# A depthwise stage with keys ahead of queries, values written once to DRAM, and query rows that leave in two pieces

## The chip, the cores and the metric

One Trainium2 chip, one program on its 8 cores. The metric is the device time of the slowest core in microseconds. All cores compute the first three layers in full; of the last layer core k makes 12 of the 96 output rows.

## What is computed

The input x has 128 channels and 96 x 96 pixels, in f32. Four residual layers follow, each on a group-normalised x (32 groups of 4 channels). The change touches the first one alone:

```python
# layer 0: x = x + L0(gn(x))
qkv = conv_depthwise_3x3(x, qkv_w) + qkv_b          # 384 channels from 128, 3 per input channel
q, k, v = qkv.reshape(B, 3, C, H, W)                # 8 heads of 16
k_win, v_win = k[:, R, Cc], v[:, R, Cc]             # 8 x 8 keys of a dilated, strided neighbourhood
attn = softmax(einsum('bijnd,bipjqnd->bijnpq', q * 16 ** -0.5, k_win))
out = einsum('bijnpq,bipjqnd->bijnd', attn, v_win)
out = einsum('bchw,oc->bohw', out, proj_w) + proj_b
```

Layer 1 passes messages from row to row, down and up, with a 9-tap convolution. Layer 2 is a 3x3 convolution with bias. Layer 3 is a deformable convolution with attention on the channels. None of these three is changed.

## The kernel before

The windows share one parity of rows and columns, so keys and values are needed on a 48 x 48 grid alone, queries on all 96 x 96 pixels.

**Depthwise stage.** TensorE makes keys and values in six units (`depthwise(u, q)`, L1122 to L1150) of eight grid rows. A unit is 9 taps of twelve 32x32 products, which also make one chunk of four pixel rows of queries for the lower third of the image. Chunks 6 and 7 have no unit left: there the same function runs with `u=None`, four products a tap. The queries of the upper two thirds come from bands of 16 rows: ScalarE makes the first tap (`finish_band`), VectorE adds eight taps for bands 0 to 2 (`tap`), GpSimd the taps of band 3 (`late_tap`). ScalarE empties TensorE's results in an order written out by hand, `L0_ORDER`: "band", "k", "v" and "q" empty or finish, "kr" is a rounding of the keys, "round" one of the queries, "vt" sends transposed values, "load" loads a band, "root" is the square root for layer 1's scale, "job" and "wofs" empty transposed weights.

**Parts.** Keys and queries enter the scores as sums of three bf16 parts. ScalarE rounds part 0, GpSimd subtracts it (`k_rest`), ScalarE rounds part 1 (`k_round`), GpSimd makes part 2 (`k_split`); for queries the same with `q_round` and `q_split`. The parts are stacked on partitions, 16 for a head and slot, six slots: `Q_PARTS = (0, 0, 0, 1, 1, 2)`, `K_PARTS = (0, 1, 2, 0, 1, 0)`. As that changes partitions, the parts go out to DRAM (`kparts`, `qparts`) and come back in one transfer a slot (L464 and L474; L479 and L483). Before, GpSimd takes `k_rest` of unit i ahead of the last step of unit i-1, and touches no query before the last key. SyncE's queue holds all key transfers first, then row 0's queries, row 1's leaving, and values.

**Values** are transposed on TensorE to grid position by channel, evacuated by ScalarE (L883), and written twice to DRAM (L889), the second time shifted by `VSHIFT = 4` positions. So one read of 1088-byte runs gives a tile's two windows where they lie four columns apart.

**Attention stage.** 72 tiles of 8 x 16 pixels, twelve rows (tr) of six tiles (tc). A tile has two windows of 11 x 11 keys. The six lines of work of a tile: `scores` (L1194, needs all six query slots of its row and its mask), VectorE's maximum and subtraction (L1551, L1556), ScalarE's exponential (L933), transposes (L1206) emptied by ScalarE (L940), `weigh` (L1219, needs the values), normalising, a transpose (L1244), the projection (L1249) and the addition to x (L1575). TensorE runs scores two tiles ahead. A value buffer (four of them) comes free by `o_ready`, for which SyncE waits in `values_in`; between its value loads it handles the query rows. As a queue is in order, whatever stands behind a wait there waits too. A row's buffers alternate (tr % 2). The scores of row 0 also wait for all key slots and TensorE for `wofs`.

Of the kernel before, what the change touches and what calls it, by code (L numbers as in the profile page):

```python
# [16 lines left out]
ALU = mybir.AluOpType  # L17
# [47 lines left out]
VSHIFT = 4  # L65


def value_loads(n):


    tc = n % TC
    return 1 if window(2 * tc + 1) - window(2 * tc) in (0, VSHIFT) else 2
# [72 lines left out]
def build_program(nc, d, consts, first, qmask, kmask, xq, kparts, qparts, values, out):  # L145

    with ExitStack() as ctx:
# [177 lines left out]
        qkvw_ready wt_ps wt_ev wprep fs_scaled f_cut l1diag  # L325
        band_zero band_in0 band_in1 q_scaled gq_ps band_ready q_ready kv_ps k_ev v_ev qc_ps qc_ev
        km_in k_rest k_round k_split k_out0 k_out1 k_in q_round q_split q_out q_in0 q_in1 qm_in0 qm_in1 qr_in0 qr_in1
# [66 lines left out]
        def chunk_job(c, first):  # L394
# [5 lines left out]
        L0_ORDER = [("band", 0), ("k", 0), ("v", 0), ("q", 0), ("band", 1), ("kr", 0), ("k", 1), ("v", 1), ("q", 1),  # L400
# [4 lines left out]
                    ("round", (1, 1)), ("job", 0), ("job", 1), ("band", 3), ("q", 7), ("job", 2), ("job", 3), ("job", 4),  # L405
                    ("wofs", 0)]
# [18 lines left out]
        def _(sp):  # L425
# [51 lines left out]
            def queries_out(tr):  # L477
                sp.wait_ge(S["q_split"], 2 * tr + 2)
                sp.dma_start(qparts[tr % 2].rearrange("j c n -> c j n"), Qsp[tr % 2]).then_inc(S["q_out"], 16)  # L479

            def queries_slots(tr, lo, hi):
                for slot, part in enumerate(Q_PARTS[lo:hi], lo):
                    sp.dma_start(Qst[tr % 2][HD * slot:HD * (slot + 1)],  # L483
                                 qparts[tr % 2, part].rearrange("(h d) n -> d h n", d=HD)
                                 ).then_inc(S[f"q_in{tr % 2}"], 16)

            def x_in(tr):
                sp.dma_start(X[:, 8 * W * tr:8 * W * (tr + 1)], xf[:, 8 * W * tr:8 * W * (tr + 1)]
                             ).then_inc(S[f"x_back{tr % 2}"], 16)

            def queries_first(tr):
                sp.wait_ge(S["q_out"], 16 * (tr + 1))
                if tr < 2:

                    sp.wait_ge(S["kv_ps"], Q_FREE[tr])
                if tr >= 2:

                    sp.wait_ge(S["s_ready"], TC * (tr - 1))
                queries_slots(tr, 0, 3)
                if tr >= 2:  # L500
                    m = qmask[0:KR, ROWQ // 2 * tr:ROWQ // 2 * (tr + 1)]
                    sp.dma_start(Qstf[tr % 2][STACK:STACK + KR], m.unsqueeze(1).broadcast_to([KR, HEADS, ROWQ // 2])
                                 ).then_inc(S[f"qr_in{tr % 2}"], 16)

            def queries_in(tr):
                queries_first(tr)
                queries_slots(tr, 3, 6)
                x_in(tr)

            def values_in(n):  # L510
                if n >= VBUFS:

                    sp.wait_ge(S["o_ready"], n - VBUFS + 1)
                tr, tc = divmod(n, TC)
                r = window(tr)
                if tc == 0:

                    last = (r + KR - 1) // 8
                    for i in range(last + 1):
                        sp.wait_ge(S[f"vt_out{i}"], 16 * 2)  # L520
                pairs = values[VSHIFT:VSHIFT + KP * KP].rearrange("(r c) e n -> r c e n", c=KP)
                if value_loads(n) == 1:
                    c = window(2 * tc)
                    e = 1 if tc == TC - 1 else 2
                    sp.dma_start(VT[n % VBUFS][0:KEYS, 0:e].rearrange("p e h d -> p (e h d)"),
                                 pairs[r:r + KR, c:c + KC, 0:e].rearrange("r c e n -> r c (e n)")
                                 ).then_inc(S[f"vt_in{n % VBUFS}"], 16)
                else:
                    for e in range(2):
                        c = window(2 * tc + e)  # L530
                        sp.dma_start(VT[n % VBUFS][0:KEYS, e].rearrange("p h d -> p (h d)"),
                                     pairs[r:r + KR, c:c + KC, 0]).then_inc(S[f"vt_in{n % VBUFS}"], 16)
            queries_out(0)
            queries_in(0)
# [3 lines left out]
            for n in range(TILES0):  # L538
# [41 lines left out]
        def _(g):  # L580
# [18 lines left out]
            for i in range(6 + 1):  # L599
                if i < 6:  # L600
                    g.wait_ge(S["k_ev"], i + 1)
                    x = kf[i % 2]
                    nc.gpsimd.tensor_tensor(x, x, kpart[i % 2][0], ALU.subtract).then_inc(S["k_rest"], 1)
                if i >= 1:

                    g.wait_ge(S["k_round"], i)
                    p = kpart[(i - 1) % 2]
                    nc.gpsimd.tensor_tensor(p[2], kf[(i - 1) % 2], p[1], ALU.subtract).then_inc(S["k_split"], 1)


            g.drain()
# [16 lines left out]
            for tr in range(2):  # L628
                query_rest(tr, 0)
                query_rest(tr, 1)  # L630

                g.wait_ge(S["kv_ps"], Q_FREE[tr])
                load_masks(tr)
# [175 lines left out]
        def _(act):  # L809
# [52 lines left out]
            def query_round(tr, j):  # L862


                if j == 0:
# [4 lines left out]
                    if tr >= 2:  # L870
                        act.wait_ge(S["q_out"], 16 * (tr - 1))
                else:
                    act.wait_ge(S["q_split"], 2 * tr + 1)
                nc.scalar.activation(Qsp[tr % 2][:, j].rearrange("p (u a b) -> p u a b", a=8, b=8),
# [3 lines left out]
            def values_out(i):  # L878
# [8 lines left out]
                for e in range(2):  # L887
                    at = VSHIFT + VB * i - VSHIFT * e
                    act.dma_start(values[at:at + VB, e].rearrange("(j p) n -> p j n", j=4),  # L889
                                  vS[i].rearrange("p j h d -> p j (h d)")).then_inc(S[f"vt_out{i}"], 16)  # L890
# [978 lines left out]
```

## Time and profile before

| | us |
|---|---|
| median of three runs | 1318.16 |
| lowest and highest run | 1310.09, 1318.35 |
| the profiled execution | 1312.34 |
| its span, slowest core (6) | 1310.2 |
| spans of the eight cores | 1292.2 to 1310.2 |
| TensorE busy, core 6 | 1149.2 (88%) |
| VectorE busy | 817.3 (62%) |
| GpSimd busy | 448.7 (34%) |
| ScalarE busy | 435.4 (33%) |

Rows of the profile are those of core 6. Times in a row count from the start of the span. The profile also gives the clock that TensorE was granted, as a share of 2.4 GHz: it has two levels here, 1.0 and 0.5 (2.4 and 1.2 GHz).

### The profile page before, as it was taken

To read this page: it belongs to the slowest core of one execution; us is meant where nothing else is said; L and a number is where in the kernel's file an instruction comes from. 1 tells how busy PE (TensorE), PEld (TensorE's weight loads), DVE (VectorE), ACT (ScalarE), POOL (GpSimd) and SP (SyncE) were. 2 spreads that over 40 slices of the span, in tenths; PEclk is the share of its full clock that TensorE was granted. 3 is DMA by queue.
4 is the path that set the end of the run, shared out by engine and by line. 5 is a ranking of instruction groups with operands and counts; after the bars stand their busy time and mean duration, and the time that the engine had idled before them with its cause. 6 is when DMAs were issued, how large, how long until landed. Compare 5 with 4: busy or idle time off the path is not lost.

```text
span 1310.2 us, 36452 instructions; the slowest of 8 cores (1292.2 to 1310.2 us)
## 1 busy us (share of the span) xinstructions
PE 1149.2 (88%) x16072; PEld 987.8 (75%) x16072; DVE 817.3 (62%) x1355; ACT 435.4 (33%) x851; POOL 448.7 (34%) x410
## 2 busy tenths in 40 slices
PE   0987999998997999999999998689797999999997
PEld 0743788877886888888888887355486999999997
DVE  6825769986885111111333334965658999999996
ACT  1443657764755200000200000100025555555542
POOL 0235446111200600000100000865346777777751
PEclk9985979997988999999999999889897999999998
DMA  9389667866754000000000000000000000000000
GB/s 238 73 197 197 116 114 147 146 143 115 134 105 170 17 3 3 3 2 3 3 3 3 3 3 2 1 1 1 1 1 1 2 1 2 7 1 2 7 1 7
DMA packets 56580, 64.53 MB, mean 49 GB/s; under 512 B 14903, under 2 KB 52209, under 8 KB 55911
## 3 DMA queue, kind: packets, MB, share of 16 engines
q1 hardware_dynamic: 46487, 56.57, 20.9%
q10 hardware_dynamic: 9440, 4.28, 1.3%
q8 instruction: 127, 2.08, 0.7%
q0 software_dynamic: 496, 1.35, 0.5%
q14 instruction: 30, 0.25, 0.1%
HBM read 50.24 MB, written 11.94 MB: 47 GB/s over the span
## 4 chain that ended last, share of the span: by engine, by line
PE 70%; DMA 9%; DVE 8%; issue 5%; POOL 3%; SPq 2%; ACT 1%; DVEq 1%; POOLq 0%; ACTq 0%
PE ps L1282 25%; PE ps L1401 14%; PE ps L1318 6%; PE ps L1386 6%; PE ps L1219 4%; DVE pad L1610 4%; PE ps L1206 4%; DMA pad<-qparts 3%; POOL work L697 2%; PE ps L1194 2%; DMA qparts<-work 2%; DMA kparts<-work 2%; PE ps L1249 2%; DMA XG<-in_x 1%; PE ps L1144 1%
## 5 line engine op out<-in xcount | busy, mean ns | idle before, releaser
L1282 PE MATMUL ps<-pad,w1T 128*64 128x96 f32 x6840 | 326.0, 249 | 34.1 <-DVE pad L1610 34.1
L1282 PEld LDWEIGHTS ps<-pad,w1T 128*64 128x64 f32 x6840 | 290.3, 136 | 69.0 <-DVE pad L1610 67.2
L1610 DVE SCALAR_TENSOR_TENSOR pad<-ps,pad 128x96 f32<-128x96 f32 x190 | 48.9, 258 | 284.3 <-PE ps L1282 284.3
L1401 PE MATMUL ps<-Fwin,pad 128*128 128x176 f32 x1296 | 219.4, 315 | 6.5 <-issue 6.5
L1401 PEld LDWEIGHTS ps<-Fwin,pad 128*128 128x128 f32 x1296 | 195.4, 191 | 8.4 <-issue 8.1
L781 POOL TENSOR_TENSOR pad<-pad 128x768 f32<-128x768 f32 x108 | 160.0, 1482 | 84.9 <-PE ps L1386 63.9
L697 POOL TENSOR_TENSOR work<-pad 128x392 f32<-128x392 f32 (+1 forms) x52 | 72.4, 1423 | 195.1 <-DVE pad L1486 195.1
L1047 ACT ACTIVATE pad<-ps 128x384 f32<-128x384 f32 x216 | 94.3, 488 | 86.5 <-PE ps L1386 86.2
L1551 DVE TENSOR_REDUCE pad<-ps 128x8 f32<-128x968 f32 x72 | 83.7, 1163 | 43.8 <-PE ps L1194 43.8
L813 ACT ACTIVATE tiny<-tiny 128x1 f32<-128x1 f32 x4 | 0.8, 203 | 321.8 <-DVE tiny L1477 321.8
L1386 PE MATMUL ps<-cst,pad 128*128 128x128 f32 x693 | 98.5, 278 | 6.3 <-DVE pad L1785 4.4
L940 ACT ACTIVATE pad<-ps 121x512 f32<-121x512 f32 x144 | 79.2, 595 | 71.7 <-PE ps L1206 70.8
L1219 PE MATMUL ps<-pad 121*64 121x17 f32 x2304 | 86.0, 217 | 7.0 <-issue 6.0
L1386 PEld LDWEIGHTS ps<-cst,pad 128*128 128x128 f32 x693 | 85.4, 144 | 8.3 <-DVE pad L1785 4.7
L1219 PEld LDWEIGHTS ps<-pad 121*64 121x64 f32 x2304 | 78.6, 145 | 16.8 <-issue 8.2
L1206 PE MATMUL ps<-cst,work 128*121 128x128 f32 x576 | 87.1, 299 | 3.4 <-issue 3.4
L1556 DVE TENSOR_TENSOR work<-ps,pad 128x968 f32<-128x968 f32 x72 | 84.0, 1167 | 5.4
L1206 PEld LDWEIGHTS ps<-cst,work 128*121 128x121 f32 x576 | 76.7, 202 | 4.7 <-issue 3.9
L933 ACT ACTIVATE work<-work 128x968 f32<-128x968 f32 x72 | 72.2, 1002 | 6.2 <-DVE work L1556 6.2
L1807 DVE TENSOR_TENSOR wcmT<-ps,wcmT 128x1056 f32<-128x1056 f32 x54 | 67.7, 1254 | 8.5 <-PE ps L1401 7.6
L1144 PE MATMUL ps<-pad,w2T 32*32 32x384 f32 x1440 | 69.8, 574 | 3.1 <-issue 3.1
L1807 DVE TENSOR_TENSOR w2T<-ps,wcmT 128x1056 f32<-128x1056 f32 x54 | 67.9, 1258 | 3.2 <-DVE pad L1785 0.4
(219 smaller groups left out, 1603.4 us busy)
## 6 DMA issues: line engine op xcount, KB each, us to landing
pad<-qparts SPq DMA_DIRECT2D x72, 192.0 KB, 6.6
qparts<-work SPq DMA_DIRECT2D x12, 576.0 KB, 3.9
pad<-values SPq DMA_DIRECT2D x48, 128.6 KB
XG<-in_x SPq DMA_DIRECT2D x4, 1152.0 KB, 13.2
XG<-in_x SPq DMA_DIRECT2D x12, 384.0 KB, 4.4
work<-in_L_conv_feat_s SPq DMA_DIRECT2D x1, 4096.0 KB
work<-kparts SPq DMA_DIRECT2D x36, 96.0 KB, 4.3
values<-work ACTq DMA_DIRECT2D x12, 204.0 KB, 4.8
```

Of the source, the lines that this page charges most:

```text
L697: nc.gpsimd.tensor_tensor(dsts[k], d[a], d[b], op).then_inc(ready, 1)
L781: nc.gpsimd.tensor_tensor(PR[c % 2].rearrange("p (s a b) -> p s a b", a=WA, b=WB), HU[par][:, sl, :].unsqueeze(3).broadcast_to([C, CH, WA, ...
L1047: nc.scalar.activation(dst, src, ACT.Copy).then_inc(S["t_ev"], 1)
L1206: i = nc.tensor.transpose(ps[0:KEYS, 4 + j, 128 * q:128 * q + 128], Sx[n % 2][:, 4 * j + q], ident)
L1219: i = mm(ps[64 * e:64 * e + 64, 6 + n % 2, 256 + VW * h:256 + VW * h + VW], PT[0:KEYS, 128 * h + 64 * e:128 * h + 64 * e + 64], VT[n % VBU ...
L1282: m = mm(ps[o, bank, 0:W], w1T[:, t, o], rows[:, src, t:t + W], start=False, stop=(t == 8))
L1386: i = nc.tensor.transpose(ps[0:rows_out, 6 + k % 2, 128 * j:128 * j + 128], s, ident)
L1401: i = mm(ps[:, 3 * (c % 2) + j // 2, 256 * (j % 2):256 * (j % 2) + WINS * CPG], PTS[(2 * c + j // 3) % 4][0:WK, 128 * (j % 3):128 * (j % 3 ...
L1551: V.tensor_reduce(smax[par], sc, AX.X, ALU.max)
L1556: V.tensor_tensor(Sx[par], sc, smax[par].unsqueeze(2).broadcast_to([C, HEADS, KEYS]), ALU.subtract).then_inc(S["s_sub"], 1)
L1610: V.scalar_tensor_tensor(out=rw, in0=ps[:, bank, 0:W].unsqueeze(1), scalar=0.0, in1=rw, op0=ALU.max, op1=ALU.add).then_inc(S["row_new"], 1)
L1807: V.tensor_tensor(GM[c % 2].rearrange("p (s c w) -> p s c w", s=CH, w=WINS), ps[:, 3 * (c % 2):3 * (c % 2) + 3, :].rearrange("p b (s n) -> ...
```

## The change

1. Keys: GpSimd takes both its steps of a unit together (`key_parts`), and row 0's query steps stand among them, row 1's behind them. `L0_ORDER` puts "kr" ahead of "q", rounds row 0 sooner and takes "root" sooner; VectorE asks for the root after band 0 in place of band 1. SyncE sends row 0 out ahead of key unit 5 and fetches its slots ahead of that unit's.
2. Query chunks 6 and 7: nine 64x128 products each, from weights that GpSimd spreads in `w1T` at the start (`qw_ready`), and interleaved otherwise with the transposes of values 4 and 5.
3. Values once in DRAM: one write a unit, and two reads for a tile, but for the last of a row: 11 reads of 544-byte runs in six tiles, for 7.
4. A query row's part 0 leaves by itself (`queries_out0`) and comes into its three slots, the mask with it (`queries_first`), later parts 1 and 2 leave (`queries_out`) and come in (`queries_last`). In terms of value load n, for row R: part 0 leaves at 6R-7 and comes at 6R-5, parts 1 and 2 leave at 6R-4 and come at 6R-3, x comes at 6R. Before, all left at 6R-4 and came at 6R-3 (slots 0 to 2, mask) and 6R-2 (slots 3 to 5), x at 6R+1.

```diff
-    return 1 if window(2 * tc + 1) - window(2 * tc) in (0, VSHIFT) else 2
+    return 1 if n % TC == TC - 1 else 2
...
+            def queries_out(tr):
+                sp.wait_ge(S["q_split"], 2 * tr + 2)
+                sp.dma_start(qparts[tr % 2, 1:3].rearrange("j c n -> c j n"), Qsp[tr % 2][:, 1:3]
+                             ).then_inc(S["q_out1"], 16)
+            def queries_out0(tr):
+                sp.wait_ge(S["q_round"], 2 * tr + 1)
+                sp.dma_start(qparts[tr % 2, 0], Qsp[tr % 2][:, 0]).then_inc(S["q_out0"], 16)
...
+            def queries_last(tr):
+                sp.wait_ge(S["q_out1"], 16 * (tr + 1))
+                queries_slots(tr, 3, 6)
...
+                for e in range(value_loads(n)):
+                    c = window(2 * tc + e)
+                    sp.dma_start(VT[n % VBUFS][0:KEYS, e].rearrange("p h d -> p (h d)"),
+                                 values[r:r + KR, c:c + KC]).then_inc(S[f"vt_in{n % VBUFS}"], 16)
             for i in range(6 + 1):
+                if i == 5:
+                    queries_out0(0)
+                    queries_out(0)
+                if i == 6:
+                    queries_in(0)
...
-            queries_out(0)
-            queries_in(0)
+            queries_out0(1)
             queries_out(1)
...
                 if 1 <= tr < TR - 1 and tc == 1:
-                    queries_first(tr + 1)
-                if 1 <= tr < TR - 1 and tc == 2:
-                    queries_slots(tr + 1, 3, 6)
-                if 1 <= tr < TR - 1 and tc == 5:
+                    queries_last(tr + 1)
+                if 1 <= tr < TR - 1 and tc == 4:
                     x_in(tr + 1)
+                if 0 <= tr < TR - 2 and tc == 3:
+                    queries_out0(tr + 2)
+                if 0 <= tr < TR - 2 and tc == 5:
+                    queries_first(tr + 2)
...
+            nc.gpsimd.memset(w1T[0:2 * QUAD], 0.0)
             g.drain()
+            nc.gpsimd.tensor_copy(w1T[0:QUAD, :, 0:3 * QUAD], qkvT[0:QUAD])
+            nc.gpsimd.tensor_copy(w1T[QUAD:2 * QUAD, :, 3 * QUAD:C], qkvT[QUAD:2 * QUAD, :, 0:QUAD]
+                                  ).then_inc(S["qw_ready"], 1)
...
+            for i in range(4):
+                key_parts(i)
+            query_rest(0, 0)
+            key_parts(4)
+            query_rest(0, 1)
+            g.wait_ge(S["kv_ps"], Q_FREE[0])
+            load_masks(0)
+            key_parts(5)
+            query_rest(1, 0)
...
-                for e in range(2):
-                    at = VSHIFT + VB * i - VSHIFT * e
-                    act.dma_start(values[at:at + VB, e].rearrange("(j p) n -> p j n", j=4),
+                at = 8 * i
+                act.dma_start(values[at:at + 8].rearrange("(j a) c n -> (a c) j n", a=2),
...
+            def query_chunk(q):
+                pe.wait_ge(S["qc_ev"], q - 1)
+                for t in range(TAPS):
+                    r = BAND * Q_BANDS + ROWS * q + t // 3
+                    i = mm(ps[:, 2 + q % 2, 0:384], w1T[0:2 * QUAD, t, :],
+                           padm[0:2 * QUAD, r:r + ROWS, t % 3:t % 3 + W], start=(t == 0), stop=(t == TAPS - 1))
+                i.then_inc(S["qc_ps"], 1)
...
+            pe.wait_ge(S["qw_ready"], 1)
+            query_chunk(6)
             transpose_values(4)
-            depthwise(None, 6)
+            query_chunk(7)
             transpose_values(5)
             transpose_early(0)
             transpose_early(1)
-            depthwise(None, 7)
```

The order by hand, after:

```python
L0_ORDER = [("band", 0), ("k", 0), ("v", 0), ("kr", 0), ("q", 0), ("band", 1), ("k", 1), ("v", 1), ("kr", 1),
            ("q", 1), ("k", 2), ("v", 2), ("kr", 2), ("q", 2), ("vt", 0), ("load", 2), ("round", (0, 0)),
            ("k", 3), ("v", 3), ("kr", 3), ("q", 3), ("vt", 1), ("root", 0), ("k", 4), ("v", 4), ("kr", 4),
            ("q", 4), ("round", (0, 1)), ("band", 2), ("vt", 2), ("k", 5), ("v", 5), ("kr", 5), ("q", 5),
            ("vt", 3), ("load", 3), ("round", (1, 0)), ("q", 6), ("vt", 4), ("round", (1, 1)), ("q", 7),
            ("vt", 5), ("job", 0), ("job", 1), ("job", 2), ("band", 3), ("job", 3), ("job", 4), ("wofs", 0)]
```

and before, from the first rounding of a query row on:

```python
("round", (0, 0)), ("k", 4), ("v", 4), ("q", 4), ("band", 2), ("kr", 4), ("vt", 2), ("k", 5), ("v", 5), ("q", 5), ("kr", 5),
("vt", 3), ("round", (0, 1)), ("root", 0), ("load", 3), ("round", (1, 0)), ("vt", 4), ("q", 6), ("vt", 5),
("round", (1, 1)), ("job", 0), ("job", 1), ("band", 3), ("q", 7), ("job", 2), ("job", 3), ("job", 4), ("wofs", 0)
```

## Rows read from the trace of the kernel before

**Rows 1.** Busy us by stretch; last columns granted clock, DMA share, GB/s.

```profile
89.90:101.50 11.60, 11.60 (x73) 3.26 (x72) 8.46 (x8) 2.15 (x4) 5.53 (x4) 0.50 0.93 206
127.20:410.00 282.80, 265.63 (x4280) 229.09 (x4280) 227.56 (x431) 179.43 (x309) 73.10 (x45) 0.90 0.66 122
410.00:1310.00 900.00, 804.15 (x10308) 712.21 (x10308) 515.72 (x851) 211.13 (x481) 336.89 (x328) 0.96 0.03 9
```

**Rows 2.** The chain of waits, 50 to 145 us: start, us, what.

```profile
57.61 2.88 DMA kparts<-work
...
108.07 7.22 DMA qparts<-work
...
117.55 0.43 SPq L483
...
118.50 10.70 DMA qparts<-work
...
132.52 10.02 DMA pad<-values
```

**Rows 3.** GpSimd in order of time: start, us, instruction [idle before].

```profile
90.02 1.63 POOL L621 TENSOR_TENSOR XG<-XG,work 128x768 f32<-128x768 f32 x1 [0.26 <-issue]
```

**Rows 4.** SyncE's queue in order of time.

```profile
95.39 12.64 SPq L474 DMA_DIRECT2D work<-kparts  x12
...
210.22 0.81 SPq L525 DMA_DIRECT2D pad<-values  x1
211.08 1.49 SPq L483 DMA_DIRECT2D pad<-qparts  x3
...
216.13 1.60 SPq L531 DMA_DIRECT2D pad<-values  x2
```

**Rows 5.** TensorE in order of time.

```profile
59.77 6.91 PE L1144 MATMUL ps<-pad,w2T 32*32 32x384 f32 x216
...
89.21 0.74 PE L1118 MATMUL ps<-cst,work 128*96 128x128 f32 x4 [3.78 <-ACT work L883]
89.88 11.74 PE L1144 MATMUL ps<-pad,w2T 32*32 32x384 f32 x72
...
117.98 0.91 PE L1103 MATMUL ps<-cst,Fwin 128*128 128x128 f32 x3
...
122.12 0.79 PE L1175 MATMUL ps<-sqT,work 128*128 128x128 f32 x2 [0.47 <-ACT sqT L833]
127.17 1.84 PE L1194 MATMUL ps<-work,pad 118*64 118x121 bf16 x32 [4.26 <-DMA pad<-qparts]
```

**Rows 6.** VectorE in order of time.

```profile
92.66 0.17 DVE L1535 RECIPROCAL tiny<-tiny 128x1 f32<-128x1 f32 x1 [22.92 <-ACT tiny L901]
...
97.56 16.48 DVE L1521 SCALAR_TENSOR_TENSOR XG<-wcmT,qw,XG 128x1536 f32<-128x1536 f32 x8
...
206.19 1.17 DVE L1556 TENSOR_TENSOR work<-ps,pad 128x968 f32<-128x968 f32 x1
...
209.48 1.17 DVE L1556 TENSOR_TENSOR work<-ps,pad 128x968 f32<-128x968 f32 x1
```

**Rows 7.** TensorE's waits, 110 to 410 us: total us, times, longest.

```profile
PE ps L1194 <- DMA pad<-qparts: 8.5, 5, 4.3
PE ps L1219 <- issue: 6.0, 3, 2.8
PE ps L1206 <- issue: 3.4, 1, 3.4
```

**Rows 8.** ScalarE in order of time.

```profile
106.80 1.82 ACT L855 ACTIVATE bandB<-bandB,tiny 128x1728 f32<-128x1728 f32 x1
```

**Rows 9.** DMA queues, 60 to 125 us: packets, MB, share of 16 engines.

```profile
q10 hardware_dynamic: 9440, 4.28, 25.8%
```

**Rows 10.** SyncE's queue and its waits, 110 to 410 us.

```profile
SPq L483 <- DMA qparts<-work: 19.3, 9, 7.5
```

**Rows 11.** The page's DMA queues over the span.

```profile
q8 instruction: 127, 2.08, 0.7%
```

More of the change, by code:

```diff
@@ new lines, in queries_slots, with x_in @@
+            def queries_slots(tr, lo, hi):
+                for slot, part in enumerate(Q_PARTS[lo:hi], lo):
+                    sp.dma_start(Qst[tr % 2][HD * slot:HD * (slot + 1)],
+                                 qparts[tr % 2, part].rearrange("(h d) n -> d h n", d=HD)
+                                 ).then_inc(S[f"q_in{tr % 2}"], 16)
+            def x_in(tr):
+                sp.dma_start(X[:, 8 * W * tr:8 * W * (tr + 1)], xf[:, 8 * W * tr:8 * W * (tr + 1)]
+                             ).then_inc(S[f"x_back{tr % 2}"], 16)
@@ new lines, in queries_first @@
+            def queries_first(tr):
+                sp.wait_ge(S["q_out0"], 16 * (tr + 1))
+                if tr < 2:
+                    sp.wait_ge(S["kv_ps"], Q_FREE[tr])
+                if tr >= 2:
+                    sp.wait_ge(S["s_ready"], TC * (tr - 1))
+                queries_slots(tr, 0, 3)
+                if tr >= 2:
+                    m = qmask[0:KR, ROWQ // 2 * tr:ROWQ // 2 * (tr + 1)]
+                    sp.dma_start(Qstf[tr % 2][STACK:STACK + KR], m.unsqueeze(1).broadcast_to([KR, HEADS, ROWQ // 2])
+                                 ).then_inc(S[f"qr_in{tr % 2}"], 16)
@@ new lines, in queries_last, with queries_in, values_in @@
+            def queries_last(tr):
+                sp.wait_ge(S["q_out1"], 16 * (tr + 1))
+                queries_slots(tr, 3, 6)
+            def queries_in(tr):
+                queries_first(tr)
+                queries_last(tr)
+                x_in(tr)
+            def values_in(n):
+                if n >= VBUFS:
+                    sp.wait_ge(S["o_ready"], n - VBUFS + 1)
+                tr, tc = divmod(n, TC)
+                r = window(tr)
+                if tc == 0:
+                    last = (r + KR - 1) // 8
+                    for i in range(last + 1):
+                        sp.wait_ge(S[f"vt_out{i}"], 16)
+                for e in range(value_loads(n)):
+                    c = window(2 * tc + e)
+                    sp.dma_start(VT[n % VBUFS][0:KEYS, e].rearrange("p h d -> p (h d)"),
+                                 values[r:r + KR, c:c + KC]).then_inc(S[f"vt_in{n % VBUFS}"], 16)
@@ L475, in _ @@
                                      kparts[k, part].rearrange("(h d) n -> d h n", d=HD)).then_inc(S["k_in"], 16)
[L477 to L503, printed above, removed]
@@ L626, in load_masks @@
                             ).then_inc(S[f"qm_in{tr % 2}"], 16)
[L628 to L633, printed above, removed]
+            for i in range(4):
[7 more added lines that the diff above has]
+            query_rest(1, 0)
+            query_rest(1, 1)
+            g.wait_ge(S["kv_ps"], Q_FREE[1])
+            load_masks(1)
             def late_tap(k):
@@ L1122, in depthwise @@
             def depthwise(u, q):
-                if u is not None and u >= 2:
+                if u >= 2:
                     pe.wait_ge(S["k_ev"], u - 1)
@@ L1859 @@
     qparts = nc.dram_tensor("qparts", (2, 3, C, ROWQ), BF16, kind="Internal").ap()
-    values = nc.dram_tensor("values", (VSHIFT + KP * KP, 2, HEADS * VW), F32, kind="Internal").ap()
+    values = nc.dram_tensor("values", (KP, KP, HEADS * VW), F32, kind="Internal").ap()
     build_program(nc, d, consts, first, qmask, kmask, xq, kparts, qparts, values, out)
```

63 lines of the change are left out of this document (16 added, 47 removed), and 4 rows, old and new, of the table L0_ORDER.

## The prediction

> **What bounds the kernel now.** I read by stage first. From 410 us on (900 of 1310 us) no changed instruction runs [rows 1], so only the first 410 us can move. They are two stretches: up to 127 us, where keys, values and the first query row are made and TensorE runs for a good part at half clock; and 127 to 410 us, where it is busy 266 of 283 us [rows 1].
>
> For the first stretch I read the chain of waits. From 57 us on it is mostly transfers: key parts go to DRAM and back, and only when the last of them has been issued does the query row start [rows 2]. The reader is to see that 108.07 us is not when the row was ready. GpSimd had done with the keys and began its share at 90.0 us, in steps of 1.6 us [rows 3]; the row then lay waiting behind twelve key loads that kept SyncE's queue for 12.6 us [rows 4]. After that come 7.2 us out, the slots, and 4.3 us in which TensorE stands before the first scores [rows 2, 5]. TensorE itself was ready at 122.9 us: its last set-up product starts at 122.12 us [rows 5]. So two chains end 4 us apart, and both must shorten.
>
> TensorE's chain: a unit of depthwise work (twelve 32x32 tiles a tap, 216 records) takes 6.91 us; a chunk with queries alone, four tiles, 72 records, takes 11.74 us [rows 5]. Same nine taps, same 384 columns; what differs is the clock, 0.50 during the chunk while TensorE was busy without a break [rows 1]. Ahead of it, from 85.4 us, lies a 3.78 us idle [rows 5].
>
> For the second stretch I read the pace of VectorE: two neighbouring tiles subtract their maxima 3.29 us apart [rows 6]. 72 tiles at that are 236 us, but 283 us pass. Of the 47 us between, 4.2 are waits on query slots (8.5 in all, 4.26 of them told already) and 9.4 are gaps marked "issue" in the middle of products [rows 7]. Much of the rest is tiles that TensorE runs at a lower clock after such gaps: the mean granted clock is 0.90 there [rows 1].
>
> **Part 1, keys and queries interleaved.** Every key unit is rested, rounded and split before the next is touched; so the first key part leaves some 8 us earlier than 57.61 us [rows 2], and the sixth unit, bound by TensorE, hardly moves: its split ends near 90 us. SyncE's queue then holds, in order: key part 5 out (90), slots of key part 4, row 0's six slots and its x, slots of key part 5. An issue of this kind costs some 0.5 us (three in 1.49 us [rows 4]): 6 + 7 + 6 = 19 issues, 9.5 us, to 100 us; with a short wait for the part to land, 101 to 102. The last query slot of before landed 9.1 us after its issue (issued by 118.0, used at 127.2 [rows 2, 5]). That gives 111 us. Bounds: a lightly loaded landing, the 2.9 us of the first key part [rows 2], gives 105, one behind a full backlog, the 10.7 us of [rows 2], gives 113. I take 111, since some 2.7 MB are issued in those 12 us.
>
> VectorE's 22.9 us idle for a square root [rows 6] goes too: the root is asked for after band 0 and answered near 72 us, so band 2's taps (16.5 us [rows 6]) run from 83 to 100 us instead of 98 to 114. VectorE is covered by TensorE's chain then; if that cover went, it would hold the start to 100 us, no later.
>
> **Part 2, the two query chunks.** Four tiles become one 64x128 product per tap, 9 for 36. The column stream is the same, so its price is not less work but the clock: 11.74 us at half clock, half of it (5.9 us) at full. It now comes straight after a transpose, and the 3.78 us idle [rows 5] has no cause left, as the chunk fills it. I take full clock, between ends of 5.9 and 11.7 us each, because no idle precedes it and more of the array works. From 85.4 us: 5.9 + 0.7 + 5.9 + 1.1 = 13.6, to 99 us, then five weight transposes and wofs at 1.4 us each with ScalarE (three of them from 117.98 to 122.12 [rows 5]; 8.4 us), and band 3's two ScalarE passes (the first 1.82 us [rows 8], together 3.6), which lay under the second chunk before and now stand between them: 111 us. If the clock is half, 11.6 us more, 122 at most, 120 if the band hides again.
>
> Here the Trainium skill (TensorE: Matmul & The Clock Gate, Part 1) says that activity releases the throttle. By that the chunks before would have sped up under way; the row shows them busy and at half throughout. So the rule alone can't promise full clock, and it is the reason why rival B isn't small.
>
> The added GpSimd zeroing and two copies of w1T run in its idle time before 46 us, and the wait for them is met 40 us early: nothing.
>
> So the start goes from 127.2 to 111: **-16 us** (bounds -6 and -20, the 122 above and the 107 at which TensorE would be free with band 3 hidden).
>
> **Part 3, values once in DRAM.** Six of twelve writes go. They are 544-byte packets, 9440 of them at 25.8% of 16 engines over 65 us [rows 9], 28 ns each; half of that is 8.4 us of all engines' time freed ahead of the start, which I count only inside part 1. Reading: a load for two windows (0.81 us of issue) becomes two (1.60 us [rows 4]), same bytes. Per row of six tiles that is 11 issues for 7, +3.2 us in SyncE's queue. Queued behind them are the query transfers and later values. The queue's work for a row becomes 11 x 0.81 + 2 x 0.5 + 6 x 0.5 + 0.4 + 0.5 = 13.8 us out of 6 x 3.28 = 19.7. Its waits for a query row to arrive in DRAM are 19.3 us over 9 rows, 2.1 each [rows 10]. 15.9 of 19.7: it fits, so nothing. If the cover goes: rival D. At the opening, values 2 to 5 stand behind row 1's slots, which wait for a transfer of 10.7 us; that ended in a 10.0 us link of the chain [rows 2]. SyncE comes free some 6 us after the first scores, where it was 5: **+1 us** (0 to +3).
>
> **Part 4, the query parts split.** Part 0 leaves a row ahead and its three slots and the mask with it, two tiles earlier. The other three, which left at 211.08 us [rows 4], then stand right behind the row's arrival: three slots, the mask and a value load (1.5 + 0.4 + 0.8 = 2.7 us of issue) are gone from between, against 0.8 us for a split load, 1.9 us; and 0.7 MB (three slots of 192 KB, the mask) no longer run ahead of them, 2 to 4 us more at the 122 to 206 GB/s of [rows 1]. The later waits on query slots are 8.5 - 4.3 = 4.2 us [rows 7]; each is smaller than that, so they go, and about 1 us of half clock with them: **-5 us** (0 to -8). What is late next is VectorE's own pace. x comes back one tile earlier too, with five tiles to spare.
>
> **Sum.** -16 + 1 - 5 = -20 on an execution of 1312.3 us (span 1310.2), so 1292. The median of the runs is 1318.2, 6 us above that execution; I take the difference from the median: **1298 us**.
>
> **Rivals.**
> B, the chunks stay at half clock (or the key transfers land only near 120). The start is then 120: -7 + 1 - 5 = -11, 1307 us. For it: the clock fell in this stretch and stayed low to the first scores [rows 1]. Against: it fell after an idle that goes.
> C, the "issue" gaps go as well. Two of them sit at the end of a row, 7 to 8 us behind a burst of slots by my reading of the queue (the gap near 170 us follows slots issued to 163 us), and 9.4 us [rows 7] with some 3 us of half clock are at stake: -32, 1286 us. For it: the bursts get smaller and TensorE's program is 216 instructions shorter. The Trainium skill (Runtime: NRT & Kernel Launch, Instruction fetch mechanics) says that instructions are refilled in blocks of 256 by DMA, mostly hidden. The profile's page shows the queue of them, 127 packets for 2.08 MB [rows 11]; the gaps show that here not all are hidden. The same cause could as well make a gap more (+5).
> D, slower: SyncE's queue becomes the bound. It decides where its waits in a row exceed 19.7 - 13.8 = 5.9 us. If a query part takes the 10.7 us of the opening [rows 2] in every row, the queue needs 24.5 us a row, 4.8 too many in ten rows: +48 - 20 = +28, 1346 us. Against: the waits are 2.1 us, and even the row at 108 us landed in 7.2 us [rows 2].
> E, the second change doesn't do what it says: scores wait for all six slots, and if the last three decide as before, part 4 is worth nothing: -15, 1303 us. For it: only these three stand in the last burst.
>
> **Chances.** Forecast 0.45 (1298), B 0.22 (1307), C 0.15 (1286), E 0.12 (1303), D 0.06 (1346). Under 1% (13 us) can't be told from no change here. Faster by over 1% (below 1305): 0.40 of the forecast, all of C, 0.10 of E and 0.05 of B, 0.70. Slower by over 1%: D, 0.06. The rest, 0.24, is the same. Range: from C's 1286, less 2 for its bounds, to B's 1307 plus 4 for its bounds: 1284 to 1311.
>
> **What would show it.** First scores near 111 us with granted clock 1.0 in both chunks (about 6 us each); row 0 leaving before key part 5; VectorE's root idle gone; no wait on query slots after the first; SyncE's queue waiting under 3 us a row for qparts; nothing moved behind the last tile but its start. Wrong it would be if the chunks are 11.7 us, if value loads become a releaser of TensorE in steady rows, or if the gaps marked "issue" grow in number.

## The result, and the profile after

The median of four runs is **1280.2 us** (1274.5 to 1281.5), beside 1314.1 us (1307.4 to 1318.4) for the kernel before on the same chip: a ratio of 0.976 (95% interval 0.972 to 0.980). The forecast of 1298 us had the direction and missed the size; 1280.2 lies below its range. Ratios here and below leave out the executions in which the cores of a die ran some per cent longer at a lower clock, which happens with any kernel; medians of us keep them.

The profiled execution took 1281.45 us, its slowest core is core 1 (span 1279.4 us). The first view is busy time by stretch, with the columns of [rows 1]: TensorE, its weight loads, VectorE, ScalarE, GpSimd, then granted clock, DMA share and GB/s.

```profile
89.00:96.00 7.00, 7.00 (x27) 3.90 (x25) 6.78 (x4) 3.90 (x8) 3.85 (x2) 1.00 0.95 200
130.00:360.00 230.00, 228.40 (x4057) 198.92 (x4054) 215.46 (x413) 170.13 (x295) 69.15 (x42) 1.00 0.73 139
768.50:1279.00 510.50, 454.02 (x2747) 393.81 (x2743) 414.72 (x464) 186.89 (x447) 309.80 (x298) 0.92 0.01 2
```

The same stretch of tiles before, and the same last stage before:

```profile
130.00:360.00 230.00, 216.69 (x3495) 187.01 (x3493) 186.53 (x349) 149.07 (x256) 70.58 (x43) 0.90 0.72 130
...
806.00:1310.00 504.00, 447.49 (x2839) 391.38 (x2835) 415.44 (x470) 186.98 (x447) 309.41 (x298) 0.94 0.01 2
```

The second line of the first fence is the result. In 230 us TensorE got 4057 products done where it had done 3495, at clock 1.00 for 0.90, and VectorE was busy 215 us for 187. The DMA share is as high as before, 0.73 and 0.72, and more is moved, 139 GB/s for 130: traffic of that density no longer stops TensorE.

TensorE in order of time (start, us, instruction, in brackets the idle before and what ended it), the answer to [rows 5]:

```profile
75.54 5.25 PE L1153 MATMUL ps<-pad,w2T 32*32 32x384 f32 x107 [3.27 <-issue]
80.72 0.64 PE L1129 MATMUL ps<-cst,work 128*96 128x128 f32 x4
81.29 6.93 PE L1153 MATMUL ps<-pad,w2T 32*32 32x384 f32 x216
88.79 0.61 PE L1129 MATMUL ps<-cst,work 128*96 128x128 f32 x4 [0.57 <-ACT work L895]
89.33 6.07 PE L1166 MATMUL ps<-pad,w1T 64*128 64x384 f32 x18
...
95.90 6.07 PE L1166 MATMUL ps<-pad,w1T 64*128 64x384 f32 x18
...
111.48 0.79 PE L1194 MATMUL ps<-sqT,work 128*128 128x128 f32 x2 [0.47 <-ACT sqT L843]
117.91 1.84 PE L1213 MATMUL ps<-work,pad 118*64 118x121 bf16 x32 [5.64 <-DMA work<-kparts]
```

The chunks take 6.07 us and TensorE is free at 112.3 us, but the scores start at 117.9, released by key slots and not by query slots. SyncE's queue, the answer to [rows 4], shows why:

```profile
88.54 0.43 SPq L463 DMA_DIRECT2D qparts<-work  x1
89.01 0.43 SPq L458 DMA_DIRECT2D qparts<-work  x1
95.09 0.36 SPq L521 DMA_DIRECT2D kparts<-work  x1
95.50 4.71 SPq L531 DMA_DIRECT2D work<-kparts  x6
100.70 4.84 SPq L467 DMA_DIRECT2D pad<-qparts  x6
105.59 0.52 SPq L472 DMA_DIRECT2D XG<-in_x  x1
106.14 3.44 SPq L531 DMA_DIRECT2D work<-kparts  x6
```

Row 0 left at 88.5 us, before the last key part, as forecast. That part left at 95.09 us, and its slots were issued by 109.6. The chain of waits has as its link there:

```profile
109.15 8.67 DMA work<-kparts
```

VectorE's wait for the root, the answer to [rows 6], fell from 22.92 to 0.54 us, and TensorE's waits from 110 us to the end of the tiles, the answer to [rows 7], hold no gap marked "issue" any more (idle time for which the profile finds nothing that TensorE waited for):

```profile
72.85 0.16 DVE L1554 RECIPROCAL tiny<-tiny 128x1 f32<-128x1 f32 x1 [0.54 <-ACT tiny L912]
```

```profile
PE ps L1213 <- DMA work<-kparts: 5.6, 1, 5.6
...
PE ps L1213 <- DMA pad<-qparts: 0.4, 1, 0.4
PE ps L1238 <- DMA pad<-values: 0.3, 1, 0.3
```

A single core is one sample, so each kernel below is also read by three marks, each a median over its eight cores: **start** (VectorE's first subtraction of a maximum), **tiles** (from there to the last of the 72 subtractions) and **messages** (layer 1's first product). The last columns before the ratio are TensorE's gaps marked "issue" and its waits on query slots within the tiles (the wait for the first scores not counted), us in a core, lowest and highest of the eight. The ratio is against before on the same chip.

| kernel | start | tiles | messages | issue gaps | query waits | ratio (95%) |
|---|---|---|---|---|---|---|
| before | 127.8 | 264.4 | 407.0 | 6.1-10.6 | 3.8-6.4 | 1 |
| **after** | 118.1 | 236.3 | 370.3 | 0 | 0-0.4 | 0.976 (0.972-0.980) |
| after_again | 118.2 | 236.9 | 371.3 | 0-0.6 | 0-1.2 | 0.974 (0.967-0.982) |
| b_split | 125.7 | 240.7 | 383.4 | 0-4.0 | 0 | 0.988 (0.985-0.990) |
| b_values | 124.2 | 262.6 | 402.2 | 0-2.7 | 9.3-14.5 | 1.005 (1.001-1.009) |
| b_align | 126.8 | 262.4 | 403.7 | 6.5-11.2 | 3.4-8.1 | 1.005 (1.001-1.008) |
| c_unsplit | 117.5 | 269.2 | 402.7 | 0.9-2.9 | 12.8-16.1 | 1.000 (0.996-1.004) |
| c_burst | 117.2 | 266.1 | 399.8 | 9.9-15.2 | 1.1-5.0 | 1.003 (0.999-1.008) |
| c_vals2 | 119.8 | 243.1 | 378.5 | 1.9-4.1 | 0 | 0.979 (0.973-0.986) |
| c_oldorder | 123.2 | 236.6 | 375.6 | 0-1.3 | 0-0.8 | 0.977 (0.969-0.986) |
| c_oldchunk | 117.8 | 236.0 | 370.3 | 0-0.2 | 0-0.9 | 0.973 (0.966-0.980) |
| d_keys_band | 122.9 | 236.3 | 375.2 | 0-0.9 | 0-1.2 | 0.983 (0.980-0.986) |
| d_keys_load | 111.6 | 236.4 | 364.4 | 0-0.6 | 0 | 0.976 (0.966-0.987) |
| d_final | 112.1 | 236.3 | 364.2 | 0-1.3 | 0-0.6 | 0.970 (0.965-0.975) |

From before to after the start moved by 9.7 us and the 72 tiles shortened by 28.1 us. The forecast had put 16 on the first and 4 (5 less 1) on the second. So the question was what in the tiles is worth 28 us. Before has one trace alone, of an execution of 1312.3 us; b_align below, whose edit does nothing, is as good as a second one, with 262.4 us of tiles for 264.4.

### The profile page after: what moved, and what is told of

The parts are those of the page before. It is cut to its first block, busy times and chain, and to the rows that moved or that the text cites. A ratio compares the mean times of both kernels' runs of the same rounds, so it can differ in the third digit from the quotient of the medians.

```text
span 1279.4 us, 36305 instructions; the slowest of 8 cores (1265.3 to 1279.4 us)
## 1 busy us (share of the span) xinstructions
PE 1129.0 (88%) x15964; PEld 975.9 (76%) x15964; DVE 819.9 (64%) x1355; ACT 434.4 (34%) x851; POOL 457.2 (36%) x413
## 4 chain that ended last, share of the span: by engine, by line
PE 73%; DVE 12%; issue 5%; POOL 3%; DMA 3%; DVEq 2%; SPq 1%; ACT 1%; POOLq 0%; ACTq 0%
PE ps L1301 26%; PE ps L1420 14%; PE ps L1337 7%; PE ps L1405 6%; PE ps L1238 4%; DVE pad L1629 4%; PE ps L1225 3%; PE ps L1153 3%; POOL work L707 2%; PE ps L1213 2%; DVE work L1575 2%; PE ps L1370 2%; PE ps L1268 2%; DVE pad L1570 1%; DMA XG<-in_x 1%
## 5 line engine op out<-in xcount | busy, mean ns | idle before, releaser
L1238 PE MATMUL ps<-pad 121*64 121x17 f32 x2304 | 80.3, 211 | 0.4 <-DMA pad<-values 0.3
L1238 PEld LDWEIGHTS ps<-pad 121*64 121x64 f32 x2304 | 73.2, 138 | 9.2 <-DMA pad<-values 0.5
L1225 PE MATMUL ps<-cst,work 128*121 128x128 f32 x576 | 78.8, 280 | 0.0
L1337 PE MATMUL ps<-work,w2T 128*128 128x384 f32 x144 | 58.5, 563 | 11.9 <-POOL work L707 11.9
L1225 PEld LDWEIGHTS ps<-cst,work 128*121 128x121 f32 x576 | 68.2, 183 | 0.9
```

The lines of the kernel that those rows point to most:

```text
L1225: i = nc.tensor.transpose(ps[0:KEYS, 4 + j, 128 * q:128 * q + 128], Sx[n % 2][:, 4 * j + q], ident)
L1238: i = mm(ps[64 * e:64 * e + 64, 6 + n % 2, 256 + VW * h:256 + VW * h + VW], PT[0:KEYS, 128 * h + 64 * e:128 * h + 64 * e + 64], VT[n % VBU ...
L1337: m = mm(ps[:, 4 * par + k, 0:384], wt, rows2[par][:, k, :, x:x + W], start=(x == 0), stop=(x == 2))
```

## The experiments

### One part of the change alone, on the kernel before

**b_split**: part 4 alone.

```diff
 if 1 <= tr < TR - 1 and tc == 1:
-    queries_first(tr + 1)
-if 1 <= tr < TR - 1 and tc == 2:
-    queries_slots(tr + 1, 3, 6)
+    queries_last(tr + 1)
+if 0 <= tr < TR - 2 and tc == 3:
+    queries_out0(tr + 2)
+if 0 <= tr < TR - 2 and tc == 5:
+    queries_first(tr + 2)
```

> The kernel before with part 4 alone: a query row's part 0 leaves and comes by itself, the rest one value load earlier. Start, values and TensorE's program stay as before. Theory 1 (bursts: six slots and the mask at once keep the DMA rings full, so that query slots come late and the block of TensorE's instructions comes late too, which shows as an 'issue' gap, and the clock falls behind the gap): the 72 tiles go from 265 us to some 240, the three 'issue' gaps and the waits on query slots vanish, ratio near 0.98. Theory 2 (where the block boundaries of TensorE's program fall): only the waits on query slots go, 4 to 6 us, ratio 0.996. Theory 3 (values read in 544-byte runs): the same 4 to 6 us.

Measured: 1284.6 us beside 1302.1, ratio 0.988. The tiles went from 264.4 to 240.7 us, the start hardly moved. Part 4 alone brings 24 of the 28 us in the tiles. The gaps did not vanish as the first theory expected: up to 4.0 us a core are left, none on core 6. In the slowest core, from 110 us on, the first line is the wait for the first scores, and the second is all that is left of gaps and query waits in the tiles:

```profile
PE ps L1209 <- DMA pad<-qparts: 4.6, 1, 4.6
PE ps L1234 <- issue: 4.0, 3, 2.1
```

**b_align**: the kernel before with ten tiny products at TensorE's start, so that later instructions stand where the change puts them in TensorE's program. It asks whether the gaps went by a mere shift.

```diff
+for _ in range(10):
+    mm(ps[:, 6, 0:2], con["gmean"], con["ident"][:, 0:2], start=True, stop=True)
```

> The kernel before with ten small products added on TensorE while it stands idle ahead of the first statistics; they write a bank that nothing reads. They lengthen its program by 40 instructions, which puts the boundaries of its 256-instruction blocks where the changed kernel has them in the attention stage. Theory 2 (boundaries): the three 'issue' gaps at tiles 12, 42 and 48 vanish and the 72 tiles take some 245 us, ratio near 0.985. Theories 1 and 3: gaps stay three in number, near the ends of rows, perhaps at other rows; 72 tiles in 260 to 270 us, ratio within 0.3% of 1.

Measured: 1306.9 us, ratio 1.005, tiles 262.4 us, and the gaps stay, 6.5 to 11.2 us. The shift does nothing.

**b_values**: part 3 alone.

```diff
-    return 1 if window(2 * tc + 1) - window(2 * tc) in (0, VSHIFT) else 2
+    return 1 if n % TC == TC - 1 else 2
...
-for e in range(2):
-    at = VSHIFT + VB * i - VSHIFT * e
-    act.dma_start(values[at:at + VB, e]...
+at = 8 * i
+act.dma_start(values[at:at + 8]...
```

> The kernel before with part 3 alone: values written once and read in 11 transfers a row of six tiles instead of 7. Theory 3 (short runs let other transfers through): gaps and query waits shrink, 72 tiles in some 250 us. Theories 1 and 2: 72 tiles take 262 to 268 us as before, and the start comes up to 3 us earlier because six writes of 204 KB are gone ahead of it; ratio 0.997 to 1.002. My prediction had 0 for it.

Measured: 1308.9 us, ratio 1.005; start 3.6 us sooner, tiles 1.8 us shorter, and no gain in the time. But the idle of TensorE changed its kind: gaps of at most 2.7 us a core in place of 6.1 to 10.6, and waits on query slots of 9.3 to 14.5 us in place of 3.8 to 6.4. Reading the values in 11 short transfers for 7 moves the idle and does not remove it.

### One part undone, in the kernel after

**after_again**: the kernel after once more, unchanged.

> The changed kernel unaltered, as the measure of this chip for the other three: 0.972 to 0.980 of the kernel before, 72 tiles in 236 us, the first subtraction near 118 us.

Measured: 1271.1 us beside 1303.5, ratio 0.974; all three marks within 1 us of the first time.

**c_unsplit**: part 4 undone (the diff of b_split, the other way).

> The changed kernel with part 4 undone: a row's queries leave whole at load 6R-4 and come in two lots at 6R-3 and 6R-2, as before; order ahead of the scores, chunks and values as changed. Theory 1 (burst of the query transfers): 'issue' gaps, clock falls and query waits come back, 72 tiles in 260 us or more, since the split alone gave 24 us; 15 to 25 us slower than the changed kernel (1.012 to 1.02 of it). Rival (the parts overlap, values or order would do as well): 72 tiles in 240 to 250 us.

Measured: 1303.9 us, ratio 1.000. The whole gain is gone although parts 1 to 3 are there; the start is still 117.5 us, the tiles take 269.2. The cause shows as eight waits on query slots, and TensorE's clock is that of before. First the waits, then the stretch from 128 to 400 us, of its slowest core:

```profile
PE ps L1198 <- DMA pad<-qparts: 15.0, 8, 3.7
...
PE ps L1223 <- issue: 2.9, 2, 1.7
```

```profile
128.00:400.00 272.00, 251.93 (x4092) 219.63 (x4089) 217.13 (x416) 172.04 (x299) 67.36 (x41) 0.90 0.65 117
```

**c_burst**: part 0 still leaves early, but its three slots and the mask are fetched right ahead of the last three. What differs from the kernel after is that six slots stand in one burst.

```diff
 if 1 <= tr < TR - 1 and tc == 1:
+    queries_first(tr + 1)
     queries_last(tr + 1)
...
-if 0 <= tr < TR - 2 and tc == 5:
-    queries_first(tr + 2)
```

> The changed kernel with the split kept, but the first three slots and the mask fetched right ahead of the last three, at load 6R-3. The last slot is issued at most one value load later than in the changed kernel, and six slots and a mask stand in the rings at once. If the burst itself delays TensorE's instruction blocks: 'issue' gaps come back, 72 tiles in 250 us or more. If it is the lateness of the last slots alone that costs: no 'issue' gaps, query waits of some 1 us a row at most, 72 tiles in 237 to 243 us.

Measured: 1307.1 us, ratio 1.003, tiles 266.1 us. Waits on query slots are 1.1 to 5.0 us in a core, so the slots are not much later than wanted; the gaps marked "issue" are 9.9 to 15.2 us. SyncE's queue on core 1 and then TensorE on the same core:

```profile
169.45 1.44 SPq L467 DMA_DIRECT2D pad<-qparts  x3
170.94 0.46 SPq L486 DMA_DIRECT2D pad<-in_qmask  x1
171.44 1.34 SPq L467 DMA_DIRECT2D pad<-qparts  x3
172.82 2.46 SPq L511 DMA_DIRECT2D pad<-values  x3
```

```profile
177.32 1.10 PE L1224 MATMUL ps<-cst,work 128*121 128x128 f32 x8
...
179.27 0.93 PE L1237 MATMUL ps<-pad 121*64 121x17 f32 x25
183.26 0.61 PE L1237 MATMUL ps<-pad 121*64 121x17 f32 x7 [3.07 <-issue]
...
184.40 1.91 PE L1224 MATMUL ps<-cst,work 128*121 128x128 f32 x8
...
190.02 1.91 PE L1224 MATMUL ps<-cst,work 128*121 128x128 f32 x8
```

the stretch behind the gap,

```profile
183.00:193.00 10.00, 9.74 (x93) 8.65 (x92) 4.32 (x11) 3.56 (x6) 6.56 (x4) 0.50 0.31 95
```

and the DMA queues of that core from 172 to 184 us (packets, MB, share of 16 engines):

```profile
q1 hardware_dynamic: 1637, 1.79, 102.8%
q8 instruction: 1, 0.02, 0.9%
```

This is how such a gap is read. The burst is issued from 169.5 to 175.3 us, the transfer engines are full from 172 on, and in all that time one packet of instructions comes: it starts at 180.04 us and has landed at 181.86. TensorE stops in the middle of a group of products (25 of 32) and goes on at 183.26, 1.40 us behind the landing. Behind the 3.07 us comes the larger part of the cost: eight transposes take 1.91 us where they took 1.10, and again at 190.02, as the granted clock is at half for 10.2 us from 183.0, which costs up to 5.1. The kernel after has, on the same core from 169 to 186 us, the same eight transposes at 1.10 us in every tile, and no idle.

The same reading holds for every such gap. From 125 to 400 us the eight cores have 41 gaps marked "issue" in c_burst and 31 in before, and each of them ends 1.2 to 1.7 us behind the landing of a 16,384-byte packet of queue q8, although these packets come some 8 us apart (270 and 269 in all). So in these gaps TensorE stands for its next instructions.

**c_vals2**: part 3 undone (the diff of b_values, the other way).

> The changed kernel with part 3 undone: values written twice, read in 7 transfers a row. With the split alone on the kernel before, the 72 tiles took 240.7 us and kept small 'issue' gaps; with the values once as well, 236.3. If the values' shape makes that difference: 72 tiles in 239 to 242 us and a start 1 to 4 us later than the changed kernel (six more writes of 204 KB ahead of it), 4 to 8 us slower in all. If not: 236 to 237 us in the 72 tiles and only the start differs.

Measured: 1284.6 us, ratio 0.979, tiles 243.1 us for 236.3, gaps 1.9 to 4.1 us in a core for none, messages 8 us later than in the kernel after. So part 3, put at nothing, is worth some 7 us in the tiles once part 4 is there, through the few gaps that b_split still has. On the same chip c_oldchunk, below, whose marks are those of the kernel after, took 1275.8 us, 8.8 less.

**c_oldorder**: part 1 undone (hand-written order, GpSimd's and SyncE's order, the root after band 1).

```diff
-if i == 5:
-    queries_out0(0)
-    queries_out(0)
-if i == 6:
-    queries_in(0)
...
+queries_out0(0)
+queries_out(0)
+queries_in(0)
```

> The changed kernel with part 1 undone: keys, queries, root and bands in the order of before on ScalarE, GpSimd, VectorE and SyncE; the new chunks, values once and the split stay. If the order is what brought the start forward: row 0 again leaves behind the twelve key loads, first subtraction at 122 to 126 us for 118, 4 to 8 us slower than the changed kernel; the chunks still take 6.1 us each. If the chunks and the fewer writes did it: first subtraction near 118 us and no difference.

Measured: 1281.8 us, ratio 0.977; start 123.2 us for 118.1, tiles unchanged. On five cores the first scores waited 10.1 to 13.0 us on query slots, which stand behind the key slots as before. On cores 1, 3 and 7 the chunks ran at half clock. Core 1, then core 0, TensorE in order of time:

```profile
83.95 0.72 PE L1127 MATMUL ps<-cst,work 128*96 128x128 f32 x4 [1.99 <-ACT work L893]
84.60 11.89 PE L1164 MATMUL ps<-pad,w1T 64*128 64x384 f32 x18
...
97.43 11.89 PE L1164 MATMUL ps<-pad,w1T 64*128 64x384 f32 x18
```

```profile
81.56 0.61 PE L1127 MATMUL ps<-cst,work 128*96 128x128 f32 x4 [0.82 <-ACT work L893]
82.10 6.07 PE L1164 MATMUL ps<-pad,w1T 64*128 64x384 f32 x18
```

The product is the same. The idle ahead was 1.45, 1.96 and 1.99 us on the three cores at half clock, and 0.82 to 1.29 us on the five that stayed at full. This compares cores of one execution; no run sets that idle by itself.

**c_oldchunk**: part 2's products undone (36 of 32x32 a chunk again), its place in TensorE's order kept.

```diff
-query_chunk(6)
+depthwise(None, 6)
 transpose_values(4)
-query_chunk(7)
+depthwise(None, 7)
```

> The changed kernel with part 2 undone: four 32x32 products a tap in chunks 6 and 7, in the changed places, with no long idle of TensorE ahead of them. If the idle ahead was what put the clock down: 6 us each at full clock as in the changed kernel, first subtraction near 118 us, no difference. If four small tiles can't hold the clock: it falls during the first chunk although TensorE never stands still, 8 to 11.7 us each, TensorE free near 120 us instead of 112, first subtraction at 122 to 125 us, 3 to 6 us slower than the changed kernel. The program of TensorE is as long as before again, so this shows once more what block boundaries do: by theory 1 nothing in the 72 tiles, 236 to 238 us.

Measured: 1275.8 us, ratio 0.973; start 117.8, tiles 236.0. The 32x32 form runs at full clock too, 6.01 us on six cores (on two the first chunk took 6.36 and 6.74):

```profile
86.60 6.01 PE L1155 MATMUL ps<-pad,w2T 32*32 32x384 f32 x72
```

So the wider product is worth nothing in time. What brings 11.74 down to 6.07 is the place in TensorE's order, with 0.6 us of idle at most right ahead of the first chunk for 3.78.

### A better start

In the kernel after, key slots decide. These three take row 0's first slots out from behind key part 4 and move band 3's pass into the second chunk.

**d_keys_band**: SyncE's order rewritten, band 3 ahead of the last chunk.

```diff
...
+for k in range(1, 4):
+    key_out(k + 1)
+    if k == 3:
+        queries_out0(0)
+    key_slots(k)
+queries_first(0)
+queries_out(0)
+key_slots(4)
+key_out(5)
+queries_last(0)
+key_slots(5)
+x_in(0)
```

> The changed kernel with another order ahead of the first scores: row 0's part 0 leaves behind key part 4 and comes ahead of the last key part's leaving, the slots of key part 4 no longer stand behind the wait for key part 5, row 0's x comes last; ScalarE finishes band 3 ahead of the last query chunk. In the changed kernel TensorE stood 5 to 8 us before the first scores on the slots of key part 5, issued at 106 to 109.6 us. If that order of SyncE's queue is what bounds the start: wait under 1 us, first subtraction at 109 to 112 us for 118, ratio to the kernel before near 0.970. If the rings themselves are full (2.7 MB in 12 us): the last slot still lands near 117 us, ratio as the changed kernel's, 0.976.

Measured: 1278.4 us beside 1302.1, ratio 0.983, start 122.9 us, later than after. Band 3's data was asked for too late for its new place: it landed 17.6 us behind its issue. ScalarE, slowest core:

```profile
94.06 0.49 ACTq L416 DMA_DIRECT2D bandB<-in_xq  x1
...
96.42 5.37 ACTq L906 DMA_DIRECT2D values<-work  x1
```

It issues that load at 94 us and stands 5.4 us in the next issue. TensorE idles 11.6 to 17 us before its next weight transpose on all eight cores.

**d_keys_load**: the same with band 3's load asked for behind the root, ahead of key unit 4.

> As d_keys_band, where ScalarE then stood 8.5 us for band 3, whose load landed 20 us after its issue into full rings, and TensorE 17 us behind it; here that load is issued right behind the root, near 73 us. If the load's place was the fault: first subtraction at 109 to 113 us, some 6 us ahead of the changed kernel, ratio to the kernel before 0.004 to 0.006 below that of after_again. If the rings are full whatever the order: first subtraction near 118 us again and no difference.

Measured: start 111.6 us, messages 364.4, as wanted; 1280.6 us beside 1303.5, ratio 0.976 with a wide interval. Why the time didn't follow is told under the hardware.

**d_final**: the same kernel again, for its time.

> The kernel of d_keys_load again, with more rounds, for its time: its first subtraction came at 111.6 us for 118.2 of the changed kernel. If these 6.6 us reach the end: ratio to the kernel before 0.968 to 0.972; if the late stages take them back: 0.974 to 0.976.

Measured: **1270.3 us** beside 1314.4, ratio 0.970 (0.965 to 0.975), the lowest of all. In its slowest core both chains now end together, TensorE's own being the last by a little:

```profile
110.26 0.79 PE L1200 MATMUL ps<-sqT,work 128*128 128x128 f32 x2 [0.47 <-ACT sqT L849]
111.42 1.84 PE L1219 MATMUL ps<-work,pad 118*64 118x121 bf16 x32 [0.37 <-ACT wofs L926]
```

Its interval overlaps that of the kernel after; what the traces show of the gain is the 6 us at the messages. On the same chip c_oldchunk took 1274.8 to 1276.9 us in four executions and d_final 1269.7 to 1274.3 in six, 5.5 us between the medians.

## Why the prediction was wrong in size

**Part 4 is the step that failed.** It gave -5 us. Alone on before it is -24 us in the tiles (b_split), undone in after it is +33 us (c_unsplit). The prediction counted the waits on query slots, 4.2 us, "and about 1 us of half clock with them", and left the 9.4 us of gaps to rival C. Both are one thing: a burst of six slots, mask and value loads on the transfer engines. Its victim is either a query row or TensorE's next block of instructions. c_burst shows the second nearly pure, c_unsplit and b_values the first. By either way TensorE stands up to 4.6 us at a time, and often runs tiles at half clock behind it.

The clock is the somewhat larger term, and it was mis-sized most. Over the eight cores of before, TensorE idles 12.3 to 16.2 us in the tiles by gaps and query waits (median 14.2) and is at half clock for 19 to 52 us (median 34), which costs up to half of that, 17. Together that is 31 for the 28.1 lost; in the kernel after both are gone (0 to 0.4 us idle, 0.6 to 3.8 at half clock). Idle alone doesn't order the cores: core 0 idles 16.1 us at a mean clock of 0.96 and takes 259.4 us for its tiles, core 6 idles 13.6 at 0.90 and takes 271.4. Nor did the clock fall behind every piece: in before it did behind 26 of the 44 pieces of 1 us or more. Rival C named the mechanism of the gaps and gave it 3 us of half clock; it came with chance 0.15 and 1286 us, where it ought to have been joined to the forecast.

The part's own small sum was off as well: 0.7 MB at 122 to 206 GB/s is 3.4 to 5.9 us, where 2 to 4 stands.

That the burst makes the gaps is shown (c_burst), and that TensorE then stands for an instruction packet is shown by the times. That the packet was late because it queued behind the slots is inferred: the trace doesn't tell when it was asked for.

The Trainium skill (Runtime: NRT & Kernel Launch, Instruction fetch mechanics) calls the cost of crossing a block mostly hidden. In the kernel after that agrees: 33 packets between 130 and 360 us and no gap. In before and in c_burst it does not hold: 6.1 to 15.2 us of gaps in a core.

**Part 1, right in kind, short in size.** -16 us was forecast with part 2, -9.7 came. Row 0 left ahead of key part 5 and VectorE's idle went, as said. The last landing was forecast at 9.1 us and took 8.67. Two terms missed. Key part 5 left at 95.09 us, not 90: in unit 4 TensorE had a gap of 3.27 us, and half clock behind it (107 records in 5.25 us); on cores 5 and 6, which had no gap over 1 us there, the part left at 87.7 and 89.2. And the issues from there to the last key slot took 14.5 us (95.09 to 109.58), not 9.5 and some 2 of wait: an issue cost some 0.8 us for the first twelve, at a DMA share of 0.83 to 1.15. d_keys_load starts at 111.6 us with another order of that queue and band 3 moved. That this is the forecast's 111 is luck: the forecast was for the order of the kernel after, which missed it.

**Part 2, right in size, wrong in half its reason.** Full clock, 6.07 us for the 5.9 forecast; TensorE free at 112.3 us for 111. Of the two reasons given, the idle that goes was the one (c_oldorder) and "more of the array works" was not (c_oldchunk). The prediction's reading of the Trainium skill (TensorE: Matmul & The Clock Gate, Part 1), that the rule alone can't promise full clock, stands: in c_oldorder, too, chunks that TensorE ran without a break stayed at half for both.

**Part 3**: the four more reads a row and 3.2 us more of queue cost nothing, as said; the waits on values are 0.3 us. But "nothing" for the whole part was short by about 7 us (c_vals2), and only once part 4 is there; alone it brings nothing that can be measured (b_values).

**The sum.** 14 of the 18 us by which 1298 missed are size: -34 for -20. The other 4 are the base, since before measured 1314.1 and not 1318.2. The errors in part cancel: by the marks, the tiles gave 24 us more than forecast (-28.1 for -4) and the start 6 less, and the profiled execution of the kernel after gave some 9 back behind the tiles, 902.1 us from the messages to the end for 893.0 before (medians of eight cores). That is not the change: in after_again the same stretch takes 893.5 us, so "nothing moved behind the last tile" held for the work and missed only the clock, as told under the hardware.

**The rivals.** B: no core of the kernel after had its chunks at half, three of c_oldorder did. C: above. D: SyncE's waits for query parts grew from 19.3 us in 9 waits to 40.9 in 11, 3.7 each and not under 3; it cost next to nothing, as TensorE's waits on slots and values were 0.4 and 0.3 us. E, that the last three slots decide: no, the waits on slots are gone but for 0.4 us. Its reason names the last burst, which is what counts, but it priced a smaller burst at nothing.

## What to carry to other kernels

Price a TensorE gap by what follows it, not by its length: here some 14 us of idle, in pieces of up to 4.4 us, went with 28 us of loss, as the clock fell behind many of them. When gaps marked "issue" stand some 7 us behind the last slot of a burst of transfers (6.2 to 9.2 us for those over 1 us in before and c_burst), spread the burst before anything else is tuned; a transfer that no instruction of the kernel waits for can be the one that stops an engine. And undo each part alone in both kernels: parts 3 and 4 are worth different amounts alone and together.

## What the hardware showed that was not expected

The granted clock has a level between the two that before shows. In the last stage of the kernel after it was 0.87 and 0.88 over stretches of 30 us in which TensorE was busy throughout; in after_again, the same kernel in another execution, it was 1.00 over the same work. Inside those stretches the trace shows 0.81 in pieces of 15 us (3 to 15 on the other cores).

```profile
828.00:858.00 30.00, 30.00 (x83) 17.14 (x82) 15.72 (x31) 0.00 (x0) 14.23 (x19) 0.87 0.00 1
858.00:888.00 30.00, 30.00 (x84) 17.14 (x83) 12.60 (x24) 0.00 (x0) 11.45 (x15) 0.88 0.00 1
```

```profile
829.00:859.00 30.00, 30.00 (x94) 17.58 (x93) 15.93 (x31) 0.00 (x0) 14.66 (x20) 1.00 0.00 1
```

83 products for 94 in the same 30 us. Core 1 of the kernel after spent 60 us at this level in four pieces of 15.1 us, no core of before or after_again any; that is where the 9 us of the last stretch went. In the profiled execution of d_keys_load cores 6 and 7 stood at this level for 121 us on end, took 913 us from the messages to the end where the other six took 893 to 900, and so lost more than the start had saved. All four runs on the chip of d_final show the level too.

The Trainium skill (TensorE: Matmul & The Clock Gate, Part 1) speaks of a current limiter that takes a die to 13/16 of the clock when three of its cores run dense products. The level of 0.81 agrees with that. That it takes the whole die doesn't agree with these traces: the cores move in pairs (0 and 1, 2 and 3, and so on), and in d_keys_load two cores of a die were at 0.81 and the other two not. Why it acts in one execution and not in another is open; no run was made on it.

ScalarE, too, can be stopped by an issue: in d_keys_band one write of values took 5.37 us to issue (3.8 to 8.4 over the eight cores) while the DMA share was 1.15, where the core's other writes took 0.31 to 0.35.
